# Row gathers moved ahead into the node stage, the clear of acc moved to GpSimd, the last group taken row by row, and a 32:72 lookup split

## The diff under test

The first 16 row gathers of each attention sum are issued in the node stage, behind its 49 node gathers, into a row buffer that now belongs to the layer. In layer 1 the clear of `acc` leaves VectorE in the node stage; GpSimd does it in seven parts in the projection. In all four sums the last group has a semaphore for each of its eight rows in place of one count for the group, and the last four groups are unrolled on GpSimd (and on TensorE in the plain sums). The lookup's split goes from 36:68 to 32:72. In layer 0 the weights are written into `acc` directly. One buffer of the normalisation shares memory with another.

```diff
@@ project_rows
+            @block.gpsimd
+            def _(pool):
+                for k in range(NT // up.CHUNK):
+                    pool.wait_ge(up.s_x, k + 1)
+                    pool.memset(c.acc[:, up.tiles(k), 0:D + H], 0.0).then_inc(s_clear, 1)
+                pool.wait_ge(s_clear, NT // up.CHUNK)
...
+class RowsAhead:
+    def __init__(self, s, heads, gather_idx):
+        self.gather_idx = gather_idx
+        self.rows = s.sb("rows_ahead", [P, 2, U, D + heads])
+        self.s_gat = [s.sem(f"gat{k}") for k in range(2)]
+
+    def pool_first(self, pool, table_dram):
+        for g in range(2):
+            for u in range(U):
+                t = g * U + u
+                pool.indirect_dma_start(self.rows[:, g, u, 0:D], None, table_dram,
+                                        bass.IndirectOffsetOnAxis(ap=self.gather_idx[:, t:t + 1], axis=0)) \
+                    .then_inc(self.s_gat[g], 16)
...
@@ attention_nodes
                 for t in range(NT):
                     pool.indirect_dma_start(c.seg_max[:, t, 0:H], None, rows_dram,
                                             bass.IndirectOffsetOnAxis(ap=row_idx[:, t:t + 1], axis=0)).then_inc(s_max, 16)
+                ahead.pool_first(pool, table_dram)
...
-                if not loops:
-                    dve.memset(c.acc[:, :, 0:D + H], 0.0).then_inc(s_zero, 1)
...
-                ch.step(dve.tensor_copy(c.acc[:, :, D:D + H], weight[:, :, :]))
...
-                    act.activation(weight[:, :, :], z[:, :, :], ACT.Exp).then_inc(s_w, 1)
+                    act.activation(c.acc[:, :, D:D + H], z[:, :, :], ACT.Exp).then_inc(s_w, 1)
@@ gather_rows
     def body(g, j):
+        if isinstance(g, int) and g < ahead:
+            return
...
-                                    bass.IndirectOffsetOnAxis(ap=idx[:, j, u:u + 1], axis=0)).then_inc(s_gat[j % 2], 16)
-    groups4(pool, SG, body)
+                                    bass.IndirectOffsetOnAxis(ap=idx[:, j, u:u + 1], axis=0)) \
+                .then_inc(s_last[u] if isinstance(g, int) and g == SG - 1 else s_gat[j % 2], 16)
+    groups_to_last(pool, body)
+
+
+def groups_to_last(eng, body):
+
+    groups4(eng, SG - 4, body)
+    for g in range(SG - 4, SG):
+        body(g, g % 4)
@@ gather_sum, TensorE (gather_sum_attention has the same on VectorE, ahead of multiply(j, u))
-                    pe.wait_ge(s_gat[j % 2], halves(g, j, 16 * U, 1))
+                    last = isinstance(g, int) and g == SG - 1
+                    if not last:
+                        pe.wait_ge(s_gat[j % 2], halves(g, j, 16 * U, 1))
                     for u in range(U):
+                        if last:
+                            pe.wait_ge(s_last[u], 16)
...
-                    look_up_scalars(nc, c, "look1", idx, heads, small, gathered, pool_groups=36)
+                    look_up_scalars(nc, c, "look1", idx, heads, small, gathered, pool_groups=32)
```

More of the change, by code:

```diff
@@ L1235, in project_rows @@
         up = Updating(s, c)
-        s_w, s_prod, s_fold, s_small = (s.sem(x) for x in ("w", "prod", "fold", "small"))
+        s_w, s_prod, s_fold, s_small, s_clear = (s.sem(x) for x in ("w", "prod", "fold", "small", "clear"))
         s_h, s_tr, s_ht, s_mm, s_rows, s_att = (s.sem(x) for x in ("h", "tr", "ht", "mm", "rows", "att"))
@@ L1793, in _, with attention_nodes @@
                 dve.wait_ge(s_c, 1)
-def attention_nodes(nc, c, name, heads, table_dram, loops, row_idx, rows_dram, cand_dram):
+class RowsAhead:
[10 more added lines that the diff above has]
+                    .then_inc(self.s_gat[g], 16)
+def attention_nodes(nc, c, name, heads, table_dram, loops, row_idx, rows_dram, cand_dram, ahead):
     H = heads
@@ L1805, in attention_nodes @@
         has = s.sb("has", [P, NT])
-        weight = s.sb("weight", [P, NT, H])
         node = s.sb("node", [P, NT], I32)
@@ L1813, in attention_nodes @@
         s_x, s_v, s_z, s_w, s_end = (s.sem(a) for a in ("x", "v", "z", "w", "end"))
-        s_node, s_cand, s_max, s_some, s_zero = (s.sem(a) for a in ("node", "cand", "max", "some", "zero"))
+        s_node, s_cand, s_max, s_some = (s.sem(a) for a in ("node", "cand", "max", "some"))
         with nc.Block() as block:
@@ L1862, in _ @@
                 if not loops:
-                    dve.wait_ge(s_zero, 1)
                     return
@@ L1870, in _ @@
                 dve.wait_ge(s_x, 16)
-                ch.step(dve.tensor_copy(c.acc[:, :, D:D + H], weight[:, :, :]))
                 for t in range(0, NT, 7):
                     acc = c.acc[:, t:t + 7, 0:D].rearrange("p t (h d) -> p t h d", h=H)
-                    dve.tensor_tensor(acc, acc, weight[:, t:t + 7, :].unsqueeze(3).to_broadcast([P, 7, H, D // H]),
-                                      ALU.mult).then_inc(s_end, 1)
+                    dve.tensor_tensor(acc, acc, c.acc[:, t:t + 7, D:D + H].unsqueeze(3)
+                                      .to_broadcast([P, 7, H, D // H]), ALU.mult).then_inc(s_end, 1)
                 dve.wait_ge(s_end, NT // 7)
@@ L1899, in body @@
         sp.dma_start(idx[:, j, :], order_idx[:, bass.ds(g * U, U)]).then_inc(s_idx[j], 16)
+        if isinstance(g, int) and g == 3:
+            sp.wait_ge(s_idx[0], 16)
+            sp.wait_ge(s_idx[1], 16)
         if more is not None:
@@ L1902, in stage_indices, with gather_rows @@
     groups4(sp, SG, body)
-def gather_rows(pool, table_dram, idx, rows, s_idx, s_gat, s_agg, s_passed):
+def gather_rows(pool, table_dram, idx, rows, s_idx, s_gat, s_last, s_agg, s_passed, ahead=0):
     def body(g, j):
+        if isinstance(g, int) and g < ahead:
+            return
         pool.wait_ge(s_idx[j], quarters(g, j, 16, 1))
@@ L1927, in gather_sum @@
         s_gat = [s.sem(f"gat{k}") for k in range(2)]
+        s_last = [s.sem(f"last{u}") for u in range(U)]
         s_sel, s_agg, s_acc, s_passed = (s.sem(x) for x in ("sel", "agg", "acc", "passed"))
@@ L1935, in _ @@
             def _(pool):
-                gather_rows(pool, table_dram, idx, rows, s_idx, s_gat, s_agg, s_passed)
+                gather_rows(pool, table_dram, idx, rows, s_idx, s_gat, s_last, s_agg, s_passed)
             @block.vector
@@ L1978, in body, with gather_sum_attention @@
                                   start=True, stop=True).then_inc(s_agg, 1)
-                groups4(pe, SG, body)
-def gather_sum_attention(nc, c, name, order, gather_idx, table_dram, heads, gathered, row_dram):
+                groups_to_last(pe, body)
+def gather_sum_attention(nc, c, name, order, gather_idx, table_dram, heads, gathered, ahead, row_dram):
     FEW = 10
@@ L1994, in gather_sum_attention @@
         idx = s.sb("idx", [P, 4, U], U32)
-        rows = s.sb("rows", [P, 2, U, W])
+        rows, s_gat = ahead.rows, ahead.s_gat
         sel = s.sb("sel", [P, 4, U, P])
@@ L2006, in gather_sum_attention @@
         s_idx = [s.sem(f"idx{k}") for k in range(4)]
-        s_gat = [s.sem(f"gat{k}") for k in range(2)]
+        s_last = [s.sem(f"last{u}") for u in range(U)]
         s_own = [s.sem(f"own{k}") for k in range(4)]
@@ L2025, in _ @@
             def _(pool):
-                gather_rows(pool, table_dram, idx, rows, s_idx, s_gat, s_agg, s_passed)
+                gather_rows(pool, table_dram, idx, rows, s_idx, s_gat, s_last, s_agg, s_passed, ahead=2)
             @block.scalar
@@ L2143, in group @@
                     dve.wait_ge(s_w, g + 1)
-                    dve.wait_ge(s_gat[j % 2], halves(g, j, 16 * U, 1))
+                    last = isinstance(g, int) and g == SG - 1
+                    if not last:
+                        dve.wait_ge(s_gat[j % 2], halves(g, j, 16 * U, 1))
                     for u in range(U):
+                        if last:
+                            dve.wait_ge(s_last[u], 16)
                         multiply(j, u)
@@ L2196, in divide_and_normalise @@
         mean = s.sb("mean", [P, D])
-        pairs = s.sb("pairs", [P, 2, HALF, D])
         sq = s.sb("sq", [P, 2, CHUNK, D])
+        pairs = sq[:, :, 0:HALF, :]
         eps = s.sb("eps", [P, 1])
@@ L2547, in gnn_kernel @@
                     c.gain = c.sb("gain", [P, D], side="right")
-                attention_nodes(nc, c, f"nodes{layer}", heads, rows, layer == 0, row_idx, maxima, cands)
-                gather_sum_attention(nc, c, f"sum{layer}", order, idx, rows, heads, gathered,
+                ahead = RowsAhead(s, heads, idx)
+                attention_nodes(nc, c, f"nodes{layer}", heads, rows, layer == 0, row_idx, maxima, cands, ahead)
+                gather_sum_attention(nc, c, f"sum{layer}", order, idx, rows, heads, gathered, ahead,
                                      a["L0_gnn_beta" if layer == 0 else "L1_gnn_bias"])
```

## The program it belongs to

```python
h = relu(layernorm(x))
# layers 0 and 1: attention (8 and 4 heads); layer 0 has self loops
xh = h @ W
e = leaky_relu(a_src[src] + a_dst[dst], 0.2)
m = segment_max(e, dst)
w = exp(e - m[dst])
out = segment_sum(w * xh[src], dst) / segment_sum(w, dst)
# layer 2: segment_sum(h_all[src, rel] * norm, dst); layer 3: segment_sum(norm * h[src], dst)
x = x + f(out)
```

## Where the time went without the edit

| what | value |
|---|---|
| time, median of 3 runs | 8519.08 us |
| profiled execution, its own time | 8519.78 us |
| span of the profiled execution | 8518.0 us |
| TensorE busy | 5898.4 us (69%) |
| VectorE busy | 4463.9 us (52%) |
| GpSimd busy | 5187.4 us (61%) |
| row gathers of the four sums (3328) | 3166.7 us busy, 952 ns each |
| lookup gathers of layer 1 (288) | 284.9 us busy, 989 ns each |

### Profiler output for the unedited kernel

How to read it: one execution, slowest core, us unless ns; L and a number is a source line. 1 busy time by engine, 2 the same in 40 slices (tenths; PEclk the granted TensorE clock), 3 DMA queues, 4 the chain that set the end, 5 groups by cost and what they waited for, 6 DMA issues and landing times. The chain is left out here.

```text
span 8518.0 us, 146279 instructions
## 1 busy us (share of the span) xinstructions
PE 5898.4 (69%) x31169; PEld 4265.1 (50%) x31169; DVE 4463.9 (52%) x11342; ACT 2109.7 (25%) x5269; POOL 5187.4 (61%) x5395
## 2 busy tenths in 40 slices
PE   6556657777448888767288888899965556555554
PEld 5445446666326655556266665444444444444443
DVE  7544334444356666679466666322245555455555
ACT  1112222222135555332155554121100000200000
POOL 2777757777547777527577777000067777277775
PEclk6766767676758888889688888999977776777776
DMA  2000011000124443310044344333333333333334
GB/s 74 2 2 14 15 18 8 8 8 8 29 76 107 106 106 105 81 35 4 12 106 105 105 106 100 149 152 151 150 111 104 103 104 103 73 104 103 104 103 107
DMA packets 634215, 651.35 MB, mean 76 GB/s; under 512 B 445621, under 2 KB 493313, under 8 KB 633345
## 3 DMA queue, kind: packets, MB, share of 16 engines
q0 software_dynamic: 223808, 444.16, 20.1%
q1 hardware_dynamic: 410304, 206.09, 8.4%
HBM read 465.81 MB, written 172.97 MB: 75 GB/s over the span
## 5 line engine op out<-in xcount | busy, mean ns | idle before, releaser
L1912 POOL DMA_INDIRECT sum_rows<-rows,sum_idx x3328 | 3166.7, 952 | 2139.0 <-DMA sum_idx<-c_by_dst_src_rel 901.7
L1977 PE MATMUL sum_ps<-sum_rows,sum_sel 128*128 128x256 f32 x3328 | 1218.0, 545 | 943.9 <-DMA sum_rows<-rows,sum_idx 943.9
L1977 PEld LDWEIGHTS sum_ps<-sum_rows,sum_sel 128*128 128x128 f32 x3328 | 933.9, 288 | 1228.4 <-issue 952.1
L2093 PE MATMUL sum_ps<-sum_rows,sum_sel 128*128 128x264 f32 (+1 forms) x3328 | 1250.8, 506 | 312.1 <-DVE c_acc L2138 282.5
L1953 DVE TENSOR_TENSOR c_acc<-c_acc,sum_ps 128x256 f32 x1664 | 700.6, 421 | 1027.1 <-PE sum_ps L1977 883.2
L2093 PEld LDWEIGHTS sum_ps<-sum_rows,sum_sel 128*128 128x128 f32 x3328 | 676.0, 235 | 729.2 <-DVE c_acc L2138 367.6
L388 POOL DMA_INDIRECT slots_by_src<-place_stage,place_idx x784 | 779.7, 994 | 376.4 <-issue 234.1
L388 POOL DMA_INDIRECT slots_by_dst<-place_stage,place_idx x832 | 821.3, 987 | 292.9 <-issue 251.5
L2130 DVE TENSOR_TENSOR sum_rows<-sum_rows 128x256 f32<-128x256 f32 x1664 | 700.0, 421 | 523.9 <-DMA sum_rows<-rows,sum_idx 523.9
L2418 PE MATMUL proj_ps<-proj_w,proj_h_t 128*128 128x512 f32 x1960 | 850.3, 593 | 0.1
L2138 DVE TENSOR_TENSOR c_acc<-c_acc,sum_ps 128x264 f32 (+1 forms) x1664 | 709.0, 426 | 253.8 <-issue 146.8
(11 more groups left out here) (359 smaller groups left out, 9068.8 us busy)
## 6 DMA issues: line engine op xcount, KB each, us to landing
rows<-proj_stage SPq DMA_DIRECT2D x245, 512.0 KB, 2.6
sum_rows<-rows,sum_idx POOLq DMA_INDIRECT x3328
place_own<-layer_att SPq DMA_DIRECT2D x832, 4.0 KB
slots_by_dst<-place_stage,place_idx POOLq DMA_INDIRECT x832
slots_by_src<-place_stage,place_idx POOLq DMA_INDIRECT x784
sum_own<-layer_pair SPq DMA_DIRECT2D x416, 8.0 KB
sum_own<-layer_pair SPq DMA_DIRECT2D x416, 4.0 KB
rows<-place_rows SPq DMA_DIRECT2D x49, 128.0 KB
```

Of the source, the lines that this page charges most:

```text
L1912: pool.indirect_dma_start(rows[:, j % 2, u, 0:D], None, table_dram, bass.IndirectOffsetOnAxis(ap=idx[:, j, u:u + 1], axis=0)).then_inc(s_g ...
L1977: pe.matmul(ps[:, u % BANKS, 0:D], sel[:, j % 2, u, :], rows[:, j % 2, u, :], start=True, stop=True).then_inc(s_agg, 1)
L2093: pe.matmul(ps[:, BANK0 + u % BANKS, 0:W], sel[:, j, u, :], rows[:, j % 2, u, 0:W], start=True, stop=True).then_inc(s_agg, 1)
```

## On the chip

The edit hardly moved the run time (-0.32%).

The changed kernel took 8490.67 us (median of 7 runs, 8486.58 to 8503.15) against 8519.08 us before (median of 7, 8515.84 to 8531.57): 28.4 us less, a ratio of 0.9968 with a 95% interval of 0.9956 to 0.9979. The forecast was 45.5 us less, so most of the gain came and about 17 us of it did not.

A forecast was written before the change was run, and what follows sets the result against it. GpSimd's gathers (one per 1.25 us) and their transfers were taken to pace the sums. The terms -19.7 - 9.5 + 11.1 - 4.8 - 24.6 + 2 gave -45.5 us, 8474 us; range 8455 to 8497.

The forecast's parts named there:

- The lookup: Lookup stage: GpSimd gives up 32 gathers, VectorE gets four groups; the next stage moves from 4133.24 to 4113.5, -19.7 us.
- The clear: Layer 1's node stage: without VectorE's clear of acc beside a 10.45 us gather, -9.5 us; GpSimd's clears in the projection, about +2.
- The ends of the sums: Last groups of four sums: rows taken as they land, -5.8 us per plain sum, -6.5 per attention sum, -24.6 together.
- The gathers ahead in layer 0: Layer 0's node stage: VectorE's 13.6 us multiply hides 20 us of row gathers; about -4.8 us.
- the head start: Layer 0's attention sum: the gain from row gathers issued before it, about -4.8 us.
- slower outcome: Whole kernel: slower than before, chance 0.03, about 8548 us.
- The gathers ahead in layer 1: Layer 1: 16 row gathers end the node stage some 15.8 us later, the sum wins back about 4.7; net +11.1 us.
- price for the gathers ahead: Both attention layers: net cost of row gathers moved into the node stages, 6.3 us.
- four conditions: Row gathers stall in layer 0 (+13 us), clears delay VectorE (5 each), last rows land together, unrolled groups stall (10 per sum).

## Afterwards

### Why the prediction was partly right

The kernel became 28.4 us faster (8490.67 us, ratio 0.9968). The forecast was 45.5 us faster, with a range of 8455 to 8497 us that holds the measured time. It holds it because it left 23 us above the forecast, not because the sum was right: one of its terms had the wrong sign and one was too small. **The main cause of the outcome:** the ends of the sums, the lookup and the moved clear gain about 50 us, and the row gathers moved ahead into the node stages give 21 to 24 us of it back. With these gathers put back into the sums, and all else as changed, the kernel took 8466.83 us, 49.7 us less than the 8516.56 us of the kernel before, measured beside it.

- *The lookup (forecast -19.7 us): right.* The stage became 20.3 us shorter. GpSimd's 32 gathers fewer take it off the path and VectorE's four groups more, 4.9 us each, end the stage, 0.9 us ahead of the next one. In the four kernels with the new split the lookup takes 363.3 to 363.9 us, in the two with the old one 383.1 and 383.6 us.
- *The clear (forecast -9.5 us in the node stage, +2 us in the projection): nearly right.* In layer 1 the work that follows the node gathers starts 8.7 us earlier in the stage, because no gather is held 10.45 us by VectorE's clear. The projection kept its length (107.0 against 107.1 us): GpSimd had nothing else to do there and its clears, 1.61 us each, delayed nobody by an amount that the stage shows. No run moved the clear alone; the stretch from the stage's first GpSimd instruction to that work is 66.8 to 67.8 us in the four kernels without VectorE's clear there and 74.2 and 75.4 us in the two with it.
- *The ends of the sums (forecast -24.6 us): right.* Alone they made the kernel before 22.4 us faster (8494.13 against 8516.56 us); the last add of the last sum ends 1.9 us after the last landing lets a matmul start, where it was 7.7 us.
- *The gathers ahead in layer 0 (forecast -4.8 us): the step that failed.* It had 20 us of gathers hide behind VectorE's 13.6 us multiply, so that only the head start counted. With gathers ahead in layer 0 alone the kernel took 6.9 us more than with none (8473.73 against 8466.83 us). The node stage became 8.1 us longer (96.4 us against 88.3), and in the sum the seventeenth gather came only 2.7 us earlier (21.2 us after its start, not 24.0). VectorE works on for 22.1 us after the last node gather, so 20 us would have fitted, barely. Two things were missed. Seven gathers beside the multiplies take 1.63 us or more instead of 0.94, so that GpSimd needs 25.4 us and ends 3.3 us after VectorE. And a stage that ends with GpSimd's gathers is followed by the next only 6.1 us after the last of them ended, where one that ends with VectorE is followed in 1.0 us. The forecast had named the first in its sentence on a slower outcome, but gave it no place in the sum.
- *The gathers ahead in layer 1 (forecast +11.1 us beside the clear): the right sign, undersized.* The cost is 14 to 17 us: 8490.67 us with both layers' gathers against 8473.73 us with layer 0's alone, or 14.5 us by the ratios 0.9968 and 0.9951. Twenty microseconds of gathers follow the last node gather, VectorE needs 4.4 us of that time, and the same 6.1 us come after them, which the forecast left out: the stage takes 91.4 us, against 70.6 us with no gathers ahead, 20.8 us more where 15.8 were forecast. The sum won 3.2 us and not 4.7 until its seventeenth gather (21.0 us after its start, not 24.2).

Without its price for the gathers ahead, 6.3 us, the forecast's other terms come to -51.8 us, beside the 49.7 us that the kernel without them gained; with the 21 to 24 us that they cost, to some -28 to -31 us, beside the 28.4 us measured. The 8548 us named for the slower outcome do not come out of its own four conditions: 13 us, 33 us for the clears (7 x 5, less the 2 already counted), 24.6 us and 40 us on top of 8474 us make about 8585 us. The result does not hang on that.

Why the sums win so little from sixteen rows in hand is seen in the trace: the first row can only be used when the selections, the lookup and the weights are there, 14.5 us after the sum's start (VectorE weights the first rows at 4262.17, the sum began at 4247.66), and the first buffer comes free at 21 us; eight gathers fit in that time within the sum itself. With eight ahead instead of sixteen the sums start just as early with their seventeenth gather, and the kernel took 8472.98 us, still 6.2 us more than with none. Eight gathers in layer 0 alone, which hide wholly (its node stage took 87.8 us, 87.6 us with none), might keep that gain without the cost; that was not tried.

The Trainium skill's page "SBUF — State Buffer", section "SBUF: two separate sides", says that VectorE and GpSimd share a port pair as an exclusive lock, and that GpSimd cannot write the descriptors of its DMAs while VectorE runs an operation in a performance mode with two ports. In the kernel before, a gather of 10.45 us beside a clear of 10.68 us looks like such a lock; no run shows in which mode the clear ran, and two gathers that began after it had begun took 0.94 us all the same, so the trace agrees only in part. The multiplies, which read two inputs from SBUF, held gathers too: 1.63 us instead of 0.94.

### What to carry to other kernels

Work moved ahead of a barrier is free only if its engine is done before the one that ends the stage, with its slowdown beside the other engines and the time until that engine answers the barrier counted in; the gain behind the barrier reaches no further than to the first point where something else is waited for. A wait for a whole group costs most at the end of a stage, where nothing follows that could hide it: waiting row by row there gave some 6 us in each of four sums. When two engines share a job, settle the split by which of them ends last, and count in what leaving the stage costs: here the next stage came 8.7 us after GpSimd's last gather, but 0.9 us after VectorE's last reduce.

### What was not expected of the hardware

- GpSimd is slow to leave a stage after gathers. From the end of its last one to the first instruction of the next stage it took 6.1 us after sixteen row gathers (2500.45 to 2506.53 and 4241.57 to 4247.66), 5.4 us after eight (4217.57 to 4223.00) and 8.7 us after the lookup's gathers before the change (4124.53 to 4133.24), where a last operation of VectorE was followed in 0.9 to 1.0 us. Nearly all of it is GpSimd's own step into the barrier, which comes last of all engines: 5.4 us after the last of sixteen gathers, 4.8 us after the last of eight, 7.95 us after the lookup's, where SyncE, which still moved the last rows, had been done 4.6 us earlier (4127.93). In layer 1 of the changed kernel the gathers' transfers had stopped near 4243, four microseconds before GpSimd's step at 4247.00. What the time is spent on stays open.
- Gathers beside VectorE's two-input multiplies keep step with them: one per 1.93 us, and each ends 0.8 to 0.9 us after a multiply has begun or the last has ended. That a gather is let on only between two operations of VectorE fits these seven, but not the start of the clear: in the kernel before two gathers within the clear took 0.94 us before the third was held, and with the ends alone changed three did before one of 9.21 us. Both held gathers ended 2.8 us after the clear. What holds a gather stays open; no run isolated it.
